# Graph attention on one core: masks made ahead as int8, three chains of accumulating DMAs, one Exp per step

### Which function is being tuned?

```python
h = relu(layernorm(x)); x = x + softmax((h @ W_Q) @ (h @ W_K).T * adj / sqrt(512)) @ (h @ W_V)   # layer 0
h = relu(layernorm(x))                                                                            # layer 1
mask = adj > 0
for head in range(8):
    feats = h @ kernels[head]
    diff = (feats @ attn_self[head])[:, None] - (feats @ attn_neigh[head])[None, :]
    dense = exp(-diff * diff) * mask
    dense = dense / (dense.sum(axis=1, keepdims=True) + eps)
    outs.append(dense @ feats + biases[head])
x = x + relu(concatenate(outs))
```

### What does the change do?

While the attention runs, GpSimd loads `adjT` in strips of 1,024 columns, turns each into int8 ones and zeros and stores them in DRAM. The aggregate loads these masks, eight blocks at a time, where it loaded two blocks of `adjT` in float32. The accumulating DMAs add heads 2 and 3 in every one of the first 28 steps, in three chains (step modulo 3) where there were two (step modulo 2). VectorE adds head 1 of odd steps into a tile of its own. One activation covers all four heads of a step. The memsets of GpSimd in `graph_rows` wait for the first six VectorE operations there.

```diff
@@ attend
+        def load_strip(b, q):
+            ge(pool, flagged, STRIPS * b.number + q - 1)
+            hold(pool, held_store)
+            pool.dma_start(strip[:, q % 2, :], adjT_rows[b.number, :, q * STRIP:(q + 1) * STRIP]
+                           ).then_inc(strip_loaded[q % 2], 16)
+        def store_flags(b, q):
+            n = STRIPS // 2 * b.number + q // 2
+            pool.wait_ge(strip_loaded[q % 2], 16 * (n + 1))
+            ge(pool, flags_stored[q % 2], 16 * n)
+            hold(pool, held_store)
+            pool.tensor_scalar(flags[:, q % 2, :], strip[:, q % 2, :], 0.0, None, ALU.is_gt).then_inc(flagged, 1)
+            pool.wait_ge(flagged, STRIPS * b.number + q + 1)
+            hold(pool, held_store)
+            pool.dma_start(mask_rows[q * STRIP // MC:(q + 1) * STRIP // MC, :, b.number, :
+                                     ].rearrange("c p m -> p c m"),
+                           flags[:, q % 2, :].rearrange("p (c m) -> p c m", m=MC)).then_inc(flags_stored[q % 2], 16)
@@ graph_rows
+            pool.wait_ge(norm_step, 6)
             pool.memset(terms[:, :, :, ROWS_USED:PIECE_ROWS, :], 0.0).then_inc(filled, 1)
@@ aggregate
-    DMA_HEADS = (2, 3), (3,)
+    DMA_HEADS = 2, 3
     DMA_ENDS = BLOCKS - 4
-    DVE_HEAD = 2
+    CHAINS = 3
+    DVE_HEAD = 1
-    LINGER = 2
+    LINGER = 3
...
-            for pair in range(AS, STEPS // 2):
-                chunk, _, k = at(2 * pair)
-                sp.wait_ge(masked, 2 * (pair - AS) + 2)
-                sp.dma_start(adj[:, pair % AS, :, :], adjT_view[chunk, :, k:k + 2, :]
-                             ).then_inc(adj_loaded[pair % AS], 16)
+            for i in range(MASK_SLOTS, STEPS // MASK_BLOCKS):
+                chunk, _, k = at(MASK_BLOCKS * i)
+                sp.wait_ge(masked, MASK_BLOCKS * (i - MASK_SLOTS + 1))
+                sp.dma_start(mask_tile[:, i % MASK_SLOTS, :, :], mask_dram[chunk, :, k:k + MASK_BLOCKS, :]
+                             ).then_inc(mask_loaded[i % MASK_SLOTS], 16)
...
-                pool.wait_ge(dma_added[k % 2], dma_adds(g) - 16)
-                pool.dma_start(total, w[:, g % WS, heads, :], accum_op=ALU.add).then_inc(dma_added[k % 2], 16)
+                pool.wait_ge(dma_added[chain], dma_adds(g, chain) - 16)
+                pool.dma_start(partial[:, chain, :, :], w[:, g % WS, DMA_HEADS[0]:GH, :], accum_op=ALU.add
+                               ).then_inc(dma_added[chain], 16)
...
-                for i in range(PAIRS):
-                    act.activation(w[:, slot, 2 * i:2 * i + 2, :], psD[i][:, :].rearrange("p (a m) -> p a m", a=2),
-                                   ACT.Exp, scale=res["neg_unit"][:, :]).then_inc(exped, 1)
+                act.activation(w[:, slot, :, :], psD[:, :].rearrange("p (a m) -> p a m", a=GH),
+                               ACT.Exp, scale=res["neg_unit"][:, :]).then_inc(exped, 1)
```

More of the change, by code:

```diff
@@ L53 @@
 MC = CHUNK
-ADJ_SLOTS = 4
+MASK_SLOTS = 2
+MASK_BLOCKS = 8
+I8 = mybir.dt.int8
 class RowBlock:
@@ L451, in attend @@
 def attend(nc, ident, res):
+    STRIP = 1024
+    STRIPS = N // STRIP
     with ExitStack() as stack:
@@ L473, in attend @@
         mv = sb("mv", [P, 2])
+        strip = sb("strip", [P, 2, STRIP])
+        flags = sb("flags", [P, 2, STRIP], I8)
+        strip_loaded, flags_stored = [sem("strip_loaded0"), sem("strip_loaded1")], [sem("flags_stored0"), sem("flags_stored1")]
+        flagged = sem("flagged")
         stat_step = sem("stat_step")
@@ L488, in attend @@
         x1_rows = res["x1_dram"].rearrange("(b p) d -> b p d", p=P)
+        adjT_rows = res["adjT"].rearrange("(b p) m -> b p m", p=P)
+        mask_rows = res["mask_dram"]
         @block.sync
@@ L504, in _ @@
         def _(pool):
-            def step(at):
-                a = at(1)
+            def load_strip(b, q):
[14 more added lines that the diff above has]
+                               flags[:, q % 2, :].rearrange("p (c m) -> p c m", m=MC)).then_inc(flags_stored[q % 2], 16)
+            def step(at):
+                b, a = at(0), at(1)
+                if b:
+                    load_strip(b, 0)
+                    for q in range(STRIPS):
+                        if q + 1 < STRIPS:
+                            load_strip(b, q + 1)
+                        store_flags(b, q)
                 if a:
@@ L516, in _ @@
             pool.wait_ge(x1_stored, 16 * BLOCKS)
+            for s in flags_stored:
+                pool.wait_ge(s, 16 * STRIPS // 2 * BLOCKS)
         @block.tensor
@@ L851, in _ @@
         def _(sp):
-            for pair in range(ADJ_SLOTS):
-                sp.dma_start(res["adj_tile"][:, pair, :, :], res["adjT_view"][0, :, 2 * pair:2 * pair + 2, :]
-                             ).then_inc(res["adj_loaded"][pair], 16)
+            for i in range(MASK_SLOTS):
+                sp.dma_start(res["mask_tile"][:, i, :, :],
+                             res["mask_dram"][0, :, i * MASK_BLOCKS:(i + 1) * MASK_BLOCKS, :]
+                             ).then_inc(res["mask_loaded"][i], 16)
         @block.vector
@@ L966, in aggregate @@
     WS = 8
-    AS = ADJ_SLOTS
     LEAD = 3
     TURN_AT, TURN_EVERY = 4, 6
-    DMA_HEADS = (2, 3), (3,)
+    DMA_HEADS = 2, 3
     DMA_ENDS = BLOCKS - 4
-    DVE_HEAD = 2
+    CHAINS = 3
+    DVE_HEAD = 1
     DVE_ENDS = BLOCKS - 2
-    LINGER = 2
+    LINGER = 3
     ADD_AT = TURN_AT + TURN_EVERY * MT
@@ L977, in aggregate @@
         sb, ps, sem = open_allocator(nc, stack, "w_")
-        adj, adj_loaded, adjT_view = res["adj_tile"], res["adj_loaded"], res["adjT_view"]
+        mask_tile, mask_loaded, mask_dram = res["mask_tile"], res["mask_loaded"], res["mask_dram"]
         w = sb("w", [P, WS, GH, MC])
@@ L981, in aggregate @@
         back = sb("back", [P, GH])
-        partial = sb("partial", [P, 2, 2, MC])
+        partial = sb("partial", [P, CHAINS, 2, MC])
+        dve_partial = sb("dve_partial", [P, MC])
         bias = sb("bias", [P, HEADS * F])
@@ L987, in aggregate @@
         recip = sb("recip", [P, MT, GH])
-        psD = [ps(f"psD{i}", (P, 2 * MC)) for i in range(PAIRS)]
+        psD = ps("psD", (P, GH * MC))
         psO = [ps(f"psO{i}") for i in range(PAIRS)]
@@ L995, in aggregate @@
         dve_added = sem("dve_added")
-        dma_added = [sem("dma_added0"), sem("dma_added1")]
+        dma_added = [sem(f"dma_added{i}") for i in range(CHAINS)]
         nat_ready, eps_added, recip_ready, divided = sem("nat_ready"), sem("eps_added"), sem("recip_ready"), sem("divided")
@@ L1007, in at, with dma_adds @@
             return o // GROUPS, o % GROUPS, k
-        def dma_adds(g):
+        def dma_adds(g, chain):
             q, k = divmod(g, BLOCKS)
-            return 16 * (DMA_ENDS // 2 * q + min(k // 2 + 1, DMA_ENDS // 2))
+            in_part = (DMA_ENDS - chain + CHAINS - 1) // CHAINS
+            return 16 * (in_part * q + (min(k, DMA_ENDS - 1) - chain + CHAINS) // CHAINS)
         def dve_adds(g):
@@ L1020, in on_tensor @@
         def on_tensor(k):
-            return [a for a in range(GH) if not (k < DMA_ENDS and a in DMA_HEADS[k % 2])
+            return [a for a in range(GH) if not (k < DMA_ENDS and a in DMA_HEADS)
                     and not (k < DVE_ENDS and k % 2 and a == DVE_HEAD)]
@@ L1033, in sums_of_part @@
                     waiting = waiting[GH:]
-            waiting += [(BLOCKS + i, a) for i in range(2) for a in DMA_HEADS[i]]
-            waiting += [(BLOCKS + 2, DVE_HEAD)]
+            waiting += [(BLOCKS, DVE_HEAD)]
+            waiting += [(BLOCKS + 1 + i, a) for i in range(CHAINS) for a in DMA_HEADS]
             while waiting:
@@ L1060, in add @@
                 q, k = divmod(g, BLOCKS)
-                heads = slice(DMA_HEADS[k % 2][0], GH)
-                total = partial[:, k % 2, DMA_HEADS[k % 2][0] - 2:, :]
+                chain = k % CHAINS
                 pool.wait_ge(masked, g + 1)
-                if k < 2:
+                if k < CHAINS:
                     if q:
                         pool.wait_ge(w_used, BLOCKS * q)
-                    pool.dma_start(total, w[:, g % WS, heads, :]).then_inc(dma_added[k], 16)
+                    pool.dma_start(partial[:, chain, :, :], w[:, g % WS, DMA_HEADS[0]:GH, :]
+                                   ).then_inc(dma_added[chain], 16)
                     return
-                pool.wait_ge(dma_added[k % 2], dma_adds(g) - 16)
-                pool.dma_start(total, w[:, g % WS, heads, :], accum_op=ALU.add).then_inc(dma_added[k % 2], 16)
+                pool.wait_ge(dma_added[chain], dma_adds(g, chain) - 16)
+                pool.dma_start(partial[:, chain, :, :], w[:, g % WS, DMA_HEADS[0]:GH, :], accum_op=ALU.add
+                               ).then_inc(dma_added[chain], 16)
             for q in range(PARTS):
@@ L1094, in weigh @@
                     act.wait_ge(w_used, g - WS + 1 + LINGER)
-                    act.wait_ge(dma_added[g % 2], dma_adds(g - WS))
+                    if (g - WS) % BLOCKS < DMA_ENDS:
```

(38 more changed lines are left out.)

### What did one profiled run look like?

How to read it: one execution, slowest core, us unless ns; L and a number is a source line. 1 busy time by engine, 2 the same in 40 slices (tenths; PEclk the granted TensorE clock), 3 DMA queues, 4 the chain that set the end, 5 groups by cost and what they waited for, 6 DMA issues and landing times. The chain is left out here.

```text
span 3495.4 us, 46925 instructions
## 1 busy us (share of the span) xinstructions
PE 3275.8 (94%) x17548; PEld 1290.8 (37%) x17548; DVE 2116.9 (61%) x2659; ACT 1545.0 (44%) x1675; POOL 558.5 (16%) x694
## 2 busy tenths in 40 slices
PE   5887999999999999999978899999999999999998
PEld 2443545554545555555434222222222222222222
DVE  5884333333333333333245888888888888888887
ACT  2332111111111111111134777777777777777775
POOL 1220000000000000000043222222222222222222
PEclk8998999999999999999989999999999999999999
DMA  2222122222222222222021989999999999999997
GB/s 81 71 71 97 61 67 61 65 65 61 63 63 66 66 66 66 66 66 63 12 85 58 202 194 214 213 210 214 206 217 214 217 206 213 211 214 211 215 208 161
DMA packets 180808, 452.51 MB, mean 129 GB/s; under 512 B 17024, under 2 KB 17024, under 8 KB 180672
## 3 DMA queue, kind: packets, MB, share of 16 engines
q0 software_dynamic: 75856, 218.40, 31.2%
q1 hardware_dynamic: 104816, 232.29, 21.3%
HBM read 249.30 MB, written 25.17 MB: 79 GB/s over the span
## 5 line engine op out<-in xcount | busy, mean ns | idle before, releaser
L1099 ACT ACTIVATE w_w<-w_psD,neg_unit 128x1024 f32<-128x1024 f32 x1024 | 1084.4, 1110 | 418.7 <-PE w_psD L1204 341.0
L1125 DVE SCALAR_TENSOR_TENSOR w_w<-adj_tile,w_w 128x2048 f32<-128x2048 f32 x512 | 1159.4, 2286 | 84.6 <-ACT w_w L1099 83.5
L1218 PE MATMUL w_psO<-w_w,feats 128*64 128x512 f32 x4096 | 993.4, 606 | 0.0
L535 PE MATMUL a_psS<-hT_hi,a_gT 128*128 128x512 f16 x2048 | 653.0, 381 | 10.5 <-DMA a_gT<-g_dram 10.5
L569 ACT ACTIVATE a_pT_hi<-a_psT 128x512 f16<-128x512 f32 x256 | 152.7, 597 | 1038.6 <-PE a_psT L526 1038.6
L1070 POOL DMA_DIRECT2D w_partial<-w_w x416 | 356.5, 857 | 943.2 <-DMA w_partial<-w_w 733.5
L616 DVE SCALAR_TENSOR_TENSOR a_mean<-a_psU,a_recip,v_unit 128x512 f32<-128x512 f32 x32 | 24.0, 751 | 628.4 <-issue 608.8
L1218 PEld LDWEIGHTS w_psO<-w_w,feats 128*64 128x64 f32 x4096 | 248.8, 136 | 398.5 <-issue 384.6
L535 PE MATMUL a_psS<-hT_lo,a_gT 128*128 128x512 f16 x1024 | 390.0, 381 | 0.0
L546 PE MATMUL a_psU<-v_hi,a_pT_lo 128*128 128x512 f16 x1024 | 388.6, 379 | 0.0
L546 PE MATMUL a_psU<-v_lo,a_pT_hi 128*128 128x512 f16 x1024 | 388.4, 379 | 0.0
(11 more groups left out here) (176 smaller groups left out, 2180.8 us busy)
## 6 DMA issues: line engine op xcount, KB each, us to landing
adj_tile<-adjT SPq DMA_DIRECT2D x256, 512.0 KB, 5.1
w_partial<-w_w POOLq DMA_DIRECT2D x224, 512.0 KB, 5.6
a_adj<-adj SPq DMA_DIRECT2D x128, 512.0 KB, 3.7
w_partial<-w_w POOLq DMA_DIRECT2D x224, 256.0 KB, 5.8
q_xin<-x SPq DMA_DIRECT2D x32, 256.0 KB, 2.6
g_dram<-q_gT POOLq DMA_DIRECT2D x32, 256.0 KB, 2.3
a_gT<-g_dram SPq DMA_DIRECT2D x32, 256.0 KB, 3.8
a_x_in<-x POOLq DMA_DIRECT2D x32, 256.0 KB, 2.9
```

What stands on the lines that cost most here:

```text
L535: mm = pe.matmul(psS[c % 2][:, :], gT[:, b.parity, g, t * P:(t + 1) * P], res[hT][:, t, c * TPC:(c + 1) * TPC, :], start=(i == 0), stop=(i ...
L1099: act.activation(w[:, slot, 2 * i:2 * i + 2, :], psD[i][:, :].rearrange("p (a m) -> p a m", a=2), ACT.Exp, scale=res["neg_unit"][:, :]).th ...
L1125: dve.scalar_tensor_tensor(out=w[:, slot, :, :], in0=adj[:, pair % AS, g % 2, :].unsqueeze(1).broadcast_to([P, GH, MC]), scalar=0.0, in1=w ...
L1218: mm = pe.matmul(psO[pair][F * i:F * i + F, :], feats[:, k, F * head:F * head + F], w[:, slot, 2 * pair + i, :], start=(k == 0), stop=(k = ...
```

### What were the times without the change?

| what | before |
| --- | --- |
| median of 3 runs (lowest to highest) | 3495.84 us (3495.17 to 3496.53) |
| the profiled execution: its time, its span | 3496.91 us, 3495.4 us |
| PE, DVE, ACT, POOL busy, of the span | 94%, 61%, 44%, 16% |
| from 100 to 1,800 us (attention): PE, DVE busy; share of the DMA engines | 1635.62 us, 628.28 us; 0.21 |
| from 2,500 to 3,400 us (aggregate): PE, DVE, ACT busy; share of the DMA engines | 852.89 us, 786.95 us, 644.52 us; 0.93 |
| the attention's exponential, 128x4096 (L574), mean | 3708 ns |
| L1204, distances: TensorE idle before it, for the exponential | 88.1 us |
| granted clock of TensorE, whole execution | 0.984 |

### Faster or slower?

The kernel now needs 1.5% less time.

| | median, us | lowest to highest | ratio to before, 95% interval |
| --- | --- | --- | --- |
| before, same chip | 3496.19 | 3495.17 to 3497.78 | |
| changed | 3442.93 | 3441.52 to 3444.70 | 0.9848 [0.983, 0.9865] |

The change saves 53 us, 1.5%. The forecast was 3450 us.

The account below looks back on a forecast made before the run. The aggregate was taken as bound by TensorE in steps with a turn, by ScalarE's exponentials in the others. A gain of 73 us, less 25 for late accumulations and 3 for the attention, gave 3,450 us (3,412 to 3,490).

Parts of the forecast that it names:

- the aggregate gain 73 us: Aggregate: each part gains 3 x (3.26 - 2.47) + 13 x 0.17 = 4.6 us, 73 us over 16 parts.
- The loop between distances and Exp: Aggregate steps without a turn: one Exp of 1.98 us replaces two of 1.11, saving 0.15 to 0.2 us each.
- The turns: Aggregate, TensorE's row sums: 75 fall to 64 a part, 19 turns to 16, each saving 3.26 - 2.47 us.
- The deduction for late accumulations: Aggregate: 28 of 32 steps carry all DMA work, so late accumulations hold back part of the gain; 25 us off.
- The price of an accumulation: Aggregate DMA: 5.2 us of all sixteen engines per MB, so 76 us of accumulation a part after the change.
- The rival, 3520 us by full DMA engines: Aggregate: accumulation at 5.5 us per MB or more saturates DMA engines for 28 steps; part 98 us; slower 0.15.
- The relief of the DMA engines as a gain by itself: Aggregate: DMA work falls from 90 to 86 us a part, mask loads from 26 to 7; no gain counted.
- The attention: Stage to about 1,800 us: new strips, GpSimd pass and stores find idle engines; 0 to 8 us allowed, 3 taken off.
- VectorE kept out of the way: Aggregate: masks stay at 2.29 us with int8 input; VectorE needs about 85 us a part, just under 92.

### Why was the prediction right?

The forecast was 3450 us (3412 to 3490), the time 3442.93. The main cause of the gain is that one Exp over 2,048 columns replaces two over 1,024, and that in the aggregate nearly every step in which TensorE has no row sums to make ends when the Exp ends: such a step went from 2.70 to 2.55 us. With the two Exps put back alone the kernel took 3482.85 us: 39.9 us of the 53 hang on it. The second cause is the smaller number of row-sum turns on TensorE, 16 a part instead of 19. With the old split of the sums put back alone the kernel took 3461.95 us, so it gives 19.0 us. Each of the two is worth less without the other; with both put back the kernel took 3490.90 us, so together they make 48.0 of the 53 us.

The forecast's total was right, but two terms of its sum were wrong by about as much in opposite directions. It had the aggregate gain 73 us and took off 25 for late accumulations. The aggregate gained 49 us, and next to nothing was lost to late accumulations. That 73 less 25 came so near is luck; without the 25 the forecast would have been 3425 us, 18 too low and still within its range.

- **The loop between distances and Exp.** The forecast took a step without a turn of row sums on TensorE from 2.64 to 2.47 us, 0.17 less. By the starts of its matmuls it went from 2.70 to 2.55, 0.15 less. The forecast counted 13 such steps where there were 15, since three of the 19 turns share the last step; the one error makes up for the other (13 x 0.17 = 2.21 us a part, 15 x 0.15 = 2.25). The Exp was estimated at 1.98 us from rows at 1,024 and 4,096 columns and took 1.967. This step held.
- **The turns.** The forecast had each of three turns fewer turn a step of 3.26 us into one of 2.47. The kind and count were right. The size wasn't, for two reasons. First, the two lengths were read from the chain of waits, which books 0.07 us of a step without a turn on the step with a turn ahead of it. By the starts of the matmuls the lengths are 3.19 and 2.55 us, so a turn fewer gives 0.64 us and not 0.79. Second, the new split also moves turns into steps 4 and 10 of a part, which have transposes. Before, those hid in steps that waited for the Exp. Two steps a part now take 3.68 us instead of 3.19, and in the other two the transposes cost 0.13 us (2.68 against 2.55), since less wait is left to hide them. The forecast had no term for this, and it is 2 x 0.49 + 2 x 0.13 = 1.24 us a part. The steps so add up to 15 x 0.15 + 3 x 0.64 - 1.24 = 2.93 us, and a part gained 96.59 - 93.65 = 2.94 us, not 4.6. With the transposes moved to steps without a turn the kernel took 3433.90 us, 9 us less.
- **The deduction for late accumulations.** The forecast took 25 us off for DMA engines that would be too full for 28 of 32 steps. This step failed: ScalarE waited for accumulations 7.7 us of 1,300, less than the 71.1 before, and the lengths of the steps leave nothing over that such waits could have cost. The price of an accumulation was mis-sized, too. It was put at 5.2 us of sixteen engines per MB; the changed kernel shows 0.814 x 1300 / 218.11 = 4.85.
- **The rival, 3520 us by full DMA engines.** It needed 5.5 us of sixteen engines per MB of accumulation, and the price fell to 4.85 while the masks cut the loads to a quarter (112.74 to 28.84 MB), so the DMA engines were busy 0.89 of the time. With float32 loads put back alone the DMA share was 1.03 and the kernel took 3467.10 us (one run), a loss of 24 us with 95.0 us a part, not the rival's 98.
- **The relief of the DMA engines as a gain by itself.** The forecast gave it nothing, and it is worth next to nothing: with one thing of the aggregate changed, the masks, and the memsets delayed, the kernel took 3490.90 us, 4.8 us less than before. The time of a part is all but unchanged there, 96.47 against 96.59 us, while the DMA share fell from 0.93 to 0.71. The masks pay beside the third chain and the one Exp, where float32 loads cost 24 us.
- **The attention.** 0 to 8 us were allowed for the new loads, passes and stores beside it, and 3 taken off. From its first to its last store of `x1` it took 1381.7 us instead of 1379.9.
- **What the forecast didn't see.** The first part of the aggregate ends 9.2 us earlier (2021.0 against 2030.2 us). 4.6 us of this are that part's own gain; it is more than the 2.94 of the others, as the first part has no transposes. The other 4.6 us arise where the attention ends. The last store of `x1` is issued at 1754.29 us before and 1755.02 now, and then all engines wait for GpSimd's DRAIN, which takes 5.29 us before and 0.71 now. With only the masks and the delayed memsets left of the change it takes 0.71 us too, and the aggregate's first distances begin 4.0 us earlier than before. The delayed memsets aren't the reason: without the delay the DRAIN takes 0.71 us and the kernel 3443.27 us. The code of the attention differs only in GpSimd's new work on the masks, but how that shortens the DRAIN isn't shown, and it stays open.

VectorE kept out of the way as forecast: 2,285 ns a mask with float32 and with int8.

### What carries over to other kernels?

List the steps of a stage one by one and ask what ends each: an instruction's fixed time is worth taking out only in the steps whose loop it lies in (here 0.15 us in each step without a turn, of 0.25 us saved), and small work that was free in another engine's wait has to move along when a change moves or shortens that wait (here another 9 us). A wait that the profile puts down to a full resource isn't a loss until it has been taken away: 43.5 us of waits for accumulations went, and 39.9 us came back as waits for TensorE. And the length of a repeated step is best read from the starts of one and the same instruction: taken from the pieces of a chain of waits, a turn fewer looked worth 0.79 us, and it was 0.64.

### What did the runs show of the hardware?

- A memset by GpSimd (128x7168 f16, 6.07 us) and a VectorE operation on 128x32 elements that began 0.04 us later ended together: the small one took 6.07 us instead of 0.18. GpSimd's pass over a strip in the attention (2.78 us, 128 times) left VectorE's score operations at 750 ns. In the Trainium skill, the page "SBUF — State Buffer", section "Who interferes with whom", says that a GpSimd operation and a VectorE `tensor_scalar` in a two-port mode take the shared pair of ports for a whole instruction and the other blocks, and that a VectorE instruction with at most one SBUF input outside those modes doesn't contend. Both traces agree: the small operation is a `tensor_scalar` within SBUF, the score operation reads PSUM and one SBUF tensor.
- GpSimd's DRAIN at the end of the attention took 5.29 us in the kernel in which GpSimd only issued DMAs there, and 0.71 us in every kernel in which it also worked through 128 strips. All engines waited for it. Why it differs isn't shown.
- The DMA engines' time per MB differed with the mix. Accumulations between SBUF tiles (with the other transfers of their queue) took 5.27 us of sixteen engines per MB before (0.657 x 1300 / 162.08), 4.85 with all of them of 512 KB, and 4.70 beside float32 loads at a share of 1.03. Loads took 3.13 and 2.87 us per MB. A share of 0.93 left room for 35% more accumulation once three quarters of the load bytes were gone, and even a share of 1.03 cost 1.4% of a part (94.99 against 93.65 us).
